# New order lists for TensorE, ScalarE, VectorE and GpSimd in a two-layer audio tower, with the same instructions

**Profile.** How to read it: one execution, slowest core, us unless ns; L and a number is a source line. 1 busy time by engine, 2 the same in 40 slices (tenths; PEclk the granted TensorE clock), 3 DMA queues, 4 the chain that set the end, 5 groups by cost and what they waited for, 6 DMA issues and landing times.

```text
span 346.8 us, 5322 instructions; the slowest of 8 cores (342.2 to 346.8 us)
## 1 busy us (share of the span) xinstructions
PE 310.0 (89%) x1964; PEld 252.0 (73%) x1964; DVE 215.3 (62%) x637; ACT 185.5 (53%) x387; POOL 79.9 (23%) x106
## 2 busy tenths in 40 slices
...
DMA packets 3330, 7.57 MB, mean 22 GB/s; under 512 B 428, under 2 KB 2408, under 8 KB 3048
## 3 DMA queue, kind: packets, MB, share of 16 engines
...
...
## 4 chain that ended last, share of the span: by engine, by line
PE 59%; DVE 23%; ACT 8%; POOL 3%; DMA 2%; issue 2%; SPq 1%; DVEq 0%
PE PC L993 7%; DVE MX L1357 6%; PE P L906 5%; PE P L742 5%; PE P L890 4%; ACT ET L1112 3%; PE P L681 3%; PE P L867 3%; PE P L752 3%; PE P L993 3%; DVE KZ L1341 3%; PE P L682 3%; PE P L683 3%; PE P L708 3%; PE P L780 2%; DMA XX<-in_x 2%
## 5 line engine op out<-in xcount | busy, mean ns | idle before, releaser
L1357 DVE TENSOR_REDUCE MX<-P 124x1 f32<-124x367 f32 x96 | 44.4, 530 | 2.4 <-PE P L867 2.1
L1112 ACT ACTIVATE ET<-P 124x372 f32<-124x372 f32 (+1 forms) x96 | 39.8, 496 | 6.6 <-PE P L906 5.3
L993 PE MATMUL PC<-W,G 128*124 128x128 f32 x288 | 37.4, 273 | 0.3 <-ACT G L1141 0.3
L993 PEld LDWEIGHTS PC<-W,G 128*124 128x124 f32 x288 | 35.9, 186 | 2.0 <-ACT G L1141 1.1
L1141 ACT ACTIVATE G<-PC,C 128x372 f32<-128x372 f32 x48 | 26.9, 574 | 17.3 <-PE PC L683 17.1
L906 PE MATMUL P<-Q,KZ 128*124 128x372 f32 (+1 forms) x96 | 32.5, 394 | 2.4 <-DVE Q L1368 1.3
L867 PE MATMUL P<-KZ,Q 128*124 128x372 f32 x96 | 32.3, 406 | 0.1
L607 POOL TENSOR_TENSOR smA<-smA,POWER 124x3 f32<-124x3 f32 (+1 forms) x12 | 12.2, 1021 | 83.0 <-DVE smA L1264 59.5
L641 POOL TENSOR_TENSOR smB<-smB,POWER 124x3 f32<-124x3 f32 x8 | 7.2, 897 | 97.1 <-DVE smB L1173 97.1
L1446 DVE SCALAR_TENSOR_TENSOR HC<-PC,CB,HC 124x128 f32<-124x128 f32 x72 | 20.7, 344 | 12.1 <-PE PC L993 11.7
L906 PEld LDWEIGHTS P<-Q,KZ 128*124 128x124 f32 (+1 forms) x96 | 16.5, 183 | 15.9 <-ACT ET L1112 10.1
...
## 6 DMA issues: line engine op xcount, KB each, us to landing
...
```

The costliest lines, as they stand in the source:

```text
L993: mm = pe.matmul(tm((e + 1) % 2, k.PC)[:, c, :], chunk(k.G1[:, (2 * e + j) % 4, :], c), w("w2", 2 * e + j), start=(j == 0), stop=(j == 1))
L1112: s.activation(l.ET[0:rows, h % ET_HEADS, k, :], l.P[0:rows, st_bank(i), 0:NT], ACT.Exp, scale=FACTOR).then_inc(l.exp1.sem, 1)
L1357: v.tensor_reduce(l.MX[:, u // CH, u % CH:u % CH + 1], l.P[0:TP, (1 + u) % 3, 0:L], AX.X, ALU.max)\
```

**Old kernel.**

| what | before |
|---|---|
| median of 3 runs (lowest to highest) | 348.73 us (347.13 to 349.69) |
| the profiled execution's own time | 348.63 us |
| its span on the slowest core, core 3 | 346.8 us |
| spans of the 8 cores | 342.2 to 346.8 us |
| busy: PE, PEld | 310.0 us (89%), 252.0 us (73%) |
| busy: DVE, ACT, POOL | 215.3 us (62%), 185.5 us (53%), 79.9 us (23%) |
| mean granted clock of core 3 | 0.970 |
| share of the chain that ended last | PE 59%, DVE 23%, ACT 8%, POOL 3% |

**Task.**

```python
def tok(x):                       # 9 taps, Lout = 367 tokens of 128
    wnorm = sqrt(max(window_sum(x * x), 0))
    scale = where(wnorm < 1, 1, 1 / (wnorm + EPS))
    v = conv(x, kernel) * scale
    y = tanh(max(|v|, EPS) * LAM_HALF) * sign(v)
    return relu(y + bias)
def attn0(x):                     # one head of 128
    embs = relu(x @ We1.T + be1) @ We2.T + be2
    K, Q = split(relu(x @ Wk1.T + bk1) @ Wk2.T + bk2)
    return softmax(Q @ K.T) @ embs
def ffn0(x):                      # the token's expert is fixed by its place; hidden 512
    x_attn = (layernorm(x) * ln_g + ln_b) @ attn_w.T + attn_b + x
    y = gelu(x_attn @ fc1[e].T + fc1_b[e]) @ fc2[e].T + fc2_b[e]
    return gelu(y @ next_w.T + next_b)
def attn1(x):                     # 8 heads of 16
    q, k, v = split(x @ qkv_w.T + qkv_b)
    return (softmax(q @ k.T / 4) @ v) @ out_w.T + out_b
def ffn1(x):                      # 8 experts of 256, top 2 of the router's softmax
    comb = top2(softmax(x @ Wr.T + br))
    return sum_e comb[e] * (gelu(x @ W1[e] + b1[e]) @ W2[e] + b2[e])
h = tok(x)
for f in (attn0, ffn0, attn1, ffn1):
    h = h + f(layernorm(h))
```

**Change tried.** Only the four lists in `ORDER` differ; no generator, buffer, semaphore, wait or transfer does. Cut to the places spoken of here (every list also has other, mostly neighbouring, swaps up to its end; `...` marks what is left out):

```diff
 ORDER = {
     "gpsimd": """
-        b0.presets a1.window a0.window a0.root a0.rstd1 a1.root a0.split_fc1 a1.rstd1 b1.presets b0.split_qk
-        c0.split_w1 a0.rstd2 a1.rstd2 b0.rstd1 b0.qk0 b1.rstd1 b0.qk1 b1.qk0 b0.qk2 b0.qk3 b1.qk1 b1.qk2 b1.qk3
+        a1.window a0.window a0.root a0.rstd1 a1.root b0.presets a1.rstd1 b0.split_qk b1.presets c0.split_w1
+        a0.split_fc1 a0.rstd2 a1.rstd2 b0.rstd1 b0.qk0 b0.qk1 b1.rstd1 b1.qk0 b0.qk2 b0.qk3 b1.qk1 b1.qk2 b1.qk3
...
     "tensor": """
-        a0.window a0.conv a0.conv/1 a0.conv/2 a1.window a1.conv a1.conv/1 a0.turn1 a1.conv/2 a0.hid0 a0.hid0/e
+        a0.window a0.conv a0.conv/1 a1.window a0.conv/2 a1.conv a1.conv/1 a1.conv/2 a0.turn1 a0.hid0 a0.hid0/e
         a0.hid1 a0.hid1/e a0.hid2 a0.hid2/e a0.hid3 a0.hid3/e a0.queries a0.queries/1 a0.queries/2 a0.queries/3
-        a1.turn1 a0.keys a0.keys/1 a0.keys/2 a1.hid0 a1.hid0/e a1.hid1 a1.hid1/e a1.hid2 a0.keys/3 a0.emb
-        a0.emb/1 a1.hid2/e a0.emb/2 a1.hid3 a0.scores a1.hid3/e a1.queries a1.queries/1 a1.queries/2
+        a0.keys a0.keys/1 a1.turn1 a0.keys/2 a0.keys/3 a0.emb a0.emb/1 a0.emb/2 a1.hid0 a1.hid0/e a1.hid1
+        a1.hid1/e a1.hid2 a1.hid2/e a1.hid3 a1.hid3/e a0.scores a1.queries a1.queries/1 a1.queries/2
...
-        b0.qk2 b0.qk2/k b0.qk3 b0.qk3/k b0.values b1.turn1 b1.qk0 b1.qk0/k b0.s0 b0.s0/1 b0.s1 b0.s1/1 b0.s2
+        b0.qk2 b0.qk2/k b0.qk3 b0.qk3/k b1.turn1 b0.values b0.s0 b0.s0/1 b1.qk0 b1.qk0/k b0.s1 b0.s1/1 b0.s2
...
     "vector": """
...
-        b0.norm1 b0.scale1 b0.bias b0.turn1 a1.fc2 a1.last a1.result b1.norm1 b0.qk0 b0.qk1 b1.scale1 b0.qk2
-        b1.bias b1.turn1 b0.qk3 b0.values b0.s0 b0.s0/1 b0.s1 b0.s1/1 b0.s2 b0.s2/1 b0.s3 b0.s3/1 b0.s4 b0.s4/1
+        b0.norm1 b0.scale1 b0.bias b0.turn1 a1.fc2 a1.last a1.result b0.qk0 b1.norm1 b0.qk1 b1.scale1 b1.bias
+        b0.qk2 b1.turn1 b0.qk3 b0.values b0.s0 b0.s0/1 b0.s1 b0.s1/1 b0.s2 b0.s2/1 b0.s3 b0.s3/1 b0.s4 b0.s4/1
...
```

More of the change, by code:

```diff
@@ L96 @@
     "tensor": """
-        a0.window a0.conv a0.conv/1 a0.conv/2 a1.window a1.conv a1.conv/1 a0.turn1 a1.conv/2 a0.hid0 a0.hid0/e
+        a0.window a0.conv a0.conv/1 a1.window a0.conv/2 a1.conv a1.conv/1 a1.conv/2 a0.turn1 a0.hid0 a0.hid0/e
         a0.hid1 a0.hid1/e a0.hid2 a0.hid2/e a0.hid3 a0.hid3/e a0.queries a0.queries/1 a0.queries/2 a0.queries/3
-        a1.turn1 a0.keys a0.keys/1 a0.keys/2 a1.hid0 a1.hid0/e a1.hid1 a1.hid1/e a1.hid2 a0.keys/3 a0.emb
-        a0.emb/1 a1.hid2/e a0.emb/2 a1.hid3 a0.scores a1.hid3/e a1.queries a1.queries/1 a1.queries/2
-        a1.queries/3 a1.keys a1.keys/1 a0.probsT a1.keys/2 a1.keys/3 a0.attend a0.attend/1 a0.attend/2 a1.emb
+        a0.keys a0.keys/1 a1.turn1 a0.keys/2 a0.keys/3 a0.emb a0.emb/1 a0.emb/2 a1.hid0 a1.hid0/e a1.hid1
+        a1.hid1/e a1.hid2 a1.hid2/e a1.hid3 a1.hid3/e a0.scores a1.queries a1.queries/1 a1.queries/2
+        a1.queries/3 a1.keys a1.keys/1 a1.keys/2 a0.probsT a1.keys/3 a0.attend a0.attend/1 a0.attend/2 a1.emb
         a1.emb/1 a1.emb/2 a1.scores a0.turn2 a1.probsT a0.attn a1.attend a1.attend/1 a1.attend/2 a0.fc1_0
@@ L104 @@
         a1.fc1_2 a1.fc1_3 a1.fc2 a1.fc2/1 b0.turn1 a1.fc2/2 a1.fc2/3 b0.qk0 a1.last b0.qk0/k b0.qk1 b0.qk1/k
-        b0.qk2 b0.qk2/k b0.qk3 b0.qk3/k b0.values b1.turn1 b1.qk0 b1.qk0/k b0.s0 b0.s0/1 b0.s1 b0.s1/1 b0.s2
[L106 to L110, removed]
+        b0.qk2 b0.qk2/k b0.qk3 b0.qk3/k b1.turn1 b0.values b0.s0 b0.s0/1 b1.qk0 b1.qk0/k b0.s1 b0.s1/1 b0.s2
+        b0.s2/1 b0.s3 b0.s3/1 b0.s4 b0.s4/1 b0.s5 b0.s5/1 b0.s6 b0.s6/1 b1.qk1 b0.s7 b0.s7/1 b0.s8 b1.qk1/k
+        b0.s8/1 b1.qk2 b0.s9 b0.s9/1 b1.qk2/k b0.s10 b0.s10/1 b1.qk3 b0.s11 b0.s11/1 b1.qk3/k b1.values b0.maxT
+        b1.s0 b0.st0 b0.st0/1 b0.st0/2 b0.st1 b0.st1/1 b1.s0/1 b0.st1/2 b0.st2 b0.st2/1 b0.st2/2 b0.st3 b1.s1
+        b0.st3/1 b1.s1/1 b0.st3/2 b1.s2 b0.st4 b1.s2/1 b0.st4/1 b0.st4/2 b1.s3 b1.s3/1 b1.s4 b0.av0 b1.s4/1
+        b1.s5 b1.s5/1 b0.av0/1 b0.av0/2 b0.st5 b1.s6 b0.st5/1 b1.s6/1 b1.s7 b0.st5/2 b1.s7/1 b0.st6 b1.s8
         b0.st6/1 b1.s8/1 b0.st6/2 b1.s9 b0.st7 b1.s9/1 b1.s10 b0.st7/1 b0.st7/2 b1.s10/1 b1.s11 b1.s11/1 b0.av1
-        b0.av1/1 b0.av1/2 b1.maxT b0.ctx b1.st0 b1.st0/1 b1.st0/2 b0.ctxT b1.st1 b1.st1/1 b0.proj b1.st1/2
+        b0.av1/1 b0.av1/2 b1.maxT b0.ctx b1.st0 b1.st0/1 b1.st0/2 b0.ctxT b1.st1 b1.st1/1 b1.st1/2 b0.proj
         b1.st2 b1.st2/1 b1.st2/2 b1.st3 b1.st3/1 b1.st3/2 b1.st4 b1.st4/1 b1.st4/2 b1.av0 b1.av0/1 b1.av0/2
@@ L115 @@
         b1.st6/2 c0.first b1.st7 b1.st7/1 b1.st7/2 b1.av1 b1.av1/1 b1.av1/2 a2.turn1 b1.ctx c0.combT a2.hid0
[L116 to L144, removed]
@@ L145 @@
-        c2.e7 c2.e7/1 c2.e7/2 c3.e7 c3.e7/1 c3.e7/2
+        a2.hid0/e b1.ctxT c0.bias c0.p0 b1.proj a2.hid1 a2.hid1/e c0.e0 a2.hid2 a2.hid2/e a2.hid3 a2.hid3/e
+        c0.e0/1 a2.queries a2.queries/1 c0.e0/2 c0.q0 a2.queries/2 a2.queries/3 c0.p1 c0.e1 a3.window a3.conv
+        a3.conv/1 c0.e1/1 a3.conv/2 a2.keys c0.e1/2 a2.keys/1 a2.keys/2 a2.keys/3 a2.emb a2.emb/1 c0.q1 a2.emb/2
+        a3.turn1 c0.p2 c0.e2 c0.e2/1 c0.e2/2 a3.hid0 a3.hid0/e a3.hid1 a3.hid1/e a3.hid2 a3.hid2/e a3.hid3
+        a3.hid3/e a2.scores c0.q2 c0.p3 a3.queries a3.queries/1 a3.queries/2 a3.queries/3 a2.probsT a3.keys
@@ new lines @@
+        a3.keys/1 a3.keys/2 a3.keys/3 a3.emb a3.emb/1 a3.emb/2 c0.e3 a3.scores c0.e3/1 c0.e3/2 a2.attend
+        a2.attend/1 a2.attend/2 c0.q3 a3.probsT c0.p4 c0.e4 c0.e4/1 c0.e4/2 a3.attend a3.attend/1 a3.attend/2
+        a2.turn2 c0.q4 c0.p5 a2.attn c0.e5 c0.e5/1 c0.e5/2 c0.q5 a2.fc1_0 a2.fc1_1 a2.fc1_2 a2.fc1_3 a2.fc2
+        c0.p6 c0.e6 c0.e6/1 c0.e6/2 c0.q6 a2.fc2/1 a2.fc2/2 a2.fc2/3 a3.turn2 c0.e7 c0.e7/1 c0.e7/2 a2.last
+        a3.attn c1.turn2 c1.router a3.fc1_0 a3.fc1_1 c1.first a3.fc1_2 a3.fc1_3 a3.fc2 a3.fc2/1 a3.fc2/2
@@ new lines @@
+        c1.combT b2.turn1 a3.fc2/3 c1.bias c1.p0 b2.qk0 a3.last b2.qk0/k c1.e0 c1.e0/1 c1.e0/2 b2.qk1 c1.q0
+        b2.qk1/k b2.qk2 c1.p1 c1.e1 c1.e1/1 c1.e1/2 c1.q1 b2.qk2/k b2.qk3 c1.p2 c1.e2 c1.e2/1 c1.e2/2 b3.turn1
+        b2.qk3/k b2.values c1.q2 c1.p3 b2.s0 b2.s0/1 b3.qk0 c1.e3 b3.qk0/k c1.e3/1 b2.s1 b2.s1/1 b2.s2 c1.e3/2
+        c1.q3 b2.s2/1 b2.s3 b2.s3/1 b3.qk1 c1.p4 b2.s4 c1.e4 b2.s4/1 b2.s5 c1.e4/1 b2.s5/1 b2.s6 c1.e4/2 b2.s6/1
+        b2.s7 c1.q4 b2.s7/1 b3.qk1/k b3.qk2 b2.s8 c1.p5 c1.e5 c1.e5/1 b2.s8/1 b2.s9 b2.s9/1 c1.e5/2 c1.q5 b2.s10
@@ new lines @@
+        b3.qk2/k b3.qk3 b2.s10/1 b2.s11 b2.s11/1 b3.qk3/k c1.p6 c1.e6 c1.e6/1 c1.e6/2 c1.q6 b2.maxT b3.values
+        b3.s0 b2.st0 b2.st0/1 b3.s0/1 b2.st0/2 b2.st1 b2.st1/1 b2.st1/2 b3.s1 b3.s1/1 b2.st2 b2.st2/1 b3.s2
+        b2.st2/2 b3.s2/1 b2.st3 b3.s3 b2.st3/1 b2.st3/2 b3.s3/1 b3.s4 b2.st4 b2.st4/1 b3.s4/1 b2.st4/2 b3.s5
+        b3.s5/1 b3.s6 b2.av0 b3.s6/1 b3.s7 b3.s7/1 b2.av0/1 b3.s8 b3.s8/1 b2.av0/2 b3.s9 b2.st5 b3.s9/1 b2.st5/1
+        b3.s10 b3.s10/1 b2.st5/2 b2.st6 b3.s11 b3.s11/1 b2.st6/1 c1.e7 b2.st6/2 b2.st7 b3.maxT b2.st7/1 b2.st7/2
@@ new lines @@
+        b3.st0 b3.st0/1 b3.st0/2 b2.av1 b2.av1/1 b3.st1 b3.st1/1 b3.st1/2 b2.av1/2 b3.st2 b3.st2/1 b3.st2/2
+        b2.ctx b3.st3 b3.st3/1 b3.st3/2 b3.st4 b2.ctxT b3.st4/1 b3.st4/2 b2.proj b3.av0 b3.av0/1 b3.av0/2 b3.st5
+        b3.st5/1 c1.e7/1 b3.st5/2 c1.e7/2 b3.st6 b3.st6/1 b3.st6/2 b3.st7 c2.turn2 b3.st7/1 b3.st7/2 c2.router
+        b3.av1 b3.av1/1 c2.first b3.av1/2 c2.combT b3.ctx c2.bias c2.p0 b3.ctxT c2.e0 c2.e0/1 c2.e0/2 c2.q0
+        b3.proj c2.p1 c2.e1 c2.e1/1 c2.e1/2 c2.q1 c2.p2 c2.e2 c3.turn2 c2.e2/1 c2.e2/2 c2.q2 c3.router c2.p3
@@ L146 @@
+        c2.e3 c2.e3/1 c2.e3/2 c3.first c2.q3 c2.p4 c2.e4 c3.combT c2.e4/1 c2.e4/2 c3.bias c2.q4 c3.p0 c3.e0
+        c3.e0/1 c3.e0/2 c3.q0 c2.p5 c2.e5 c3.p1 c3.e1 c3.e1/1 c3.e1/2 c3.q1 c2.e5/1 c2.e5/2 c3.p2 c3.e2 c3.e2/1
+        c3.e2/2 c3.q2 c2.q5 c3.p3 c3.e3 c3.e3/1 c3.e3/2 c3.q3 c2.p6 c3.p4 c3.e4 c3.e4/1 c3.e4/2 c3.q4 c2.e6
+        c2.e6/1 c3.p5 c3.e5 c3.e5/1 c3.e5/2 c3.q5 c2.e6/2 c2.q6 c3.p6 c3.e6 c3.e6/1 c3.e6/2 c3.q6 c2.e7 c2.e7/1
+        c2.e7/2 c3.e7 c3.e7/1 c3.e7/2
     """.split(),
@@ L148 @@
         a0.split_hid a0.tanh a0.turn1 a1.tanh a0.hid0 a0.hid0/e a0.hid1 a0.hid1/e a0.hid2 a0.hid2/e a0.hid3
-        a0.hid3/e a1.turn1 a1.hid0 a1.hid0/e a1.hid1 a1.hid1/e a1.hid2 a0.queries a0.keys a1.hid2/e a1.hid3
-        a1.hid3/e a0.exp a0.probsT a0.probsT/2 a1.queries a1.keys a1.exp a0.turn2 a0.turn2/1 a1.probsT
+        a0.hid3/e a0.queries a0.keys a1.turn1 a1.hid0 a1.hid0/e a1.hid1 a1.hid1/e a1.hid2 a1.hid2/e a1.hid3
+        a0.exp a0.probsT a0.probsT/2 a1.hid3/e a1.queries a1.keys a1.exp a0.turn2 a0.turn2/1 a1.probsT
         a1.probsT/2 a0.fc1_0 a0.fc1_1 a0.fc1_2 a0.fc1_3 a1.turn2 a1.turn2/1 a0.gelu a1.fc1_0 a1.fc1_1 a1.fc1_2
@@ L154 @@
         b0.st1/2 b0.st2 b0.st2/1 b0.st2/2 b0.st3 b0.st3/1 b0.st3/2 b0.st4 b0.st4/1 b0.st4/2 b0.av0 b0.st5
-        b0.st5/1 b0.st5/2 b0.st6 b0.st6/1 b0.st6/2 b0.st7 b0.st7/1 b0.st7/2 b0.av1 b1.st0 b1.st0/1 b0.ctxT
-        b1.st0/2 b1.st1 b1.st1/1 b1.st1/2 b1.st2 b1.st2/1 b1.st2/2 b1.st3 b1.st3/1 b1.st3/2 b1.st4 b1.st4/1
```

(34 more changed lines are left out.)

16 lines of the change are left out of this document (10 added, 6 removed).

**Forecast.** The prediction took PE to bound the kernel, busy for 310.0 of 346.8 us, so only its idle time could be won. Sum: 348.7 - 1.3 - 0.4 - 0.7 + 1.4 - 0.5 = 347.2 us, range 343.5 to 350.5.

**Effect.** New time over old: 1.0111, so slower.

The changed kernel takes 351.72 us (median of 4 runs, 351.13 to 353.81) against 348.72 us (347.13 to 349.69): the ratio is 1.0111, with a 95% interval of 1.0082 to 1.0141. It is 3.0 us slower with the same 5322 instructions.

The account below looks back on a forecast made before the run.

Parts of the forecast that it names:

- The new list puts the weight split there: PE's 1.30 us wait at 33.50 us behind GpSimd's second memsets: split there, two key steps first on PE, minus 1.3 us.
- The first memsets: First buffer set's memsets, now just before 22 us, hold a small DVE operation and ScalarE's tanh behind it: plus 1.4 us.
- Ten convolution matmuls ahead of the transposes: At PE's 3.6 us wait at 21.9 us, ten matmuls move ahead but the chain stays: at most minus 0.4 us.
- Scores ahead of batch 1's queries: At PE's 2.3 us wait for XLb, scores now stand ahead, with DVE nearly full there: minus 0.7 us.
- The swaps from 100 us on: From 100 us on, they should fill gaps of 0.1 to 0.7 us: together minus 0.5 us.
- The way to a slower time that the prediction named: Both memset groups hold up DVE on the first batch's chain, 2 to 4.4 us; later swaps bring nothing: near 351.5 us.

Follow-up runs that it names:

- the old opening and the new rest: Kernel before, all four lists kept up to the end of convolution, attention 0 and FFN 0 of batches 0 and 1, as changed behind; 346.47 us, ratio 0.9949.

**Why the prediction was wrong.**

The prediction was 347.2 us, a small gain, with 0.14 for slower by over 1%. Measured were 351.7 us. It had read the mechanism correctly from the trace before: GpSimd's memsets (28.95 to 33.37 us) stretched three normalisation operations of VectorE from 0.9 to 4.41 us, and PE waited for them. It then went wrong in these terms.

- **Main cause, and the step that failed: "The new list puts the weight split there", minus 1.3 us.** It took the memsets to be gone from beside the normalisation of batch 1 and the split to be harmless. Neither holds. The memsets of the second buffer set still follow the split without a gap, and the split holds VectorE as well: with both groups of memsets out of the way, the three operations still took 3.96 us beside the split alone. Together the two made them 8.03 us, and PE waited 3.4 us for them in the mean over the cores (1.2 before), in spite of the two steps of the keys that now come first. With GpSimd's new list as the only change the kernel took 357.2 us against 348.5; with GpSimd's old list put back into the changed kernel it took 348.3 us. In the changed kernel, moving both groups of memsets back to GpSimd's idle first 11 us gave 345.35 us, 6.4 us less than the change, and undid 6.2 of the 6.7 us that were lost by the first transposes of attention 1. That is the main cause of the measured slowdown.
- **A term that the prediction put at nothing: TensorE's clock behind the waits.** Up to the first scores of attention 0 PE spent 9.8 us at the lower of its two levels (1.2 GHz) instead of 3.4 before, and was idle for 8.6 us instead of 5.3. With GpSimd's old list put back the two were 4.3 and 4.5 us. At the lower level 128x372 matmuls start every 0.31 us instead of 0.17, so the 5.5 us that the list added at that level are worth about 2.5 us (an estimate) of the 7.0 us by which it delayed these scores.
- **The first memsets, plus 1.4 us: right in mechanism, too small.** They made two operations on 3 numbers a partition take 0.88 and 1.49 us instead of 0.16 and 0.17, and ScalarE, then PE, waited, PE for 0.6 to 2.0 us a core. Put back to the front alone (350.2 us), they brought the first transposes of attention 1 forward by 2.7 us.
- **Ten convolution matmuls ahead of the transposes, minus 0.4 us: not seen.** PE's wait for batch 0's normalisation shrank from 3.5 to 1.4 us in the mean over the cores, but another of 1.4 us, for VectorE's low half of the transposed tile, is now open behind it, and the wait for the window sums grew from 0.3 to 1.0 us.
- **Scores ahead of batch 1's queries, minus 0.7 us: not there.** With the old opening and the new rest, the stretch from the first transposes of attention 1 to the third of its scores matmuls, ahead of which both orders have the same work, took 15.7 us, in the kernel before 15.4 and in the changed kernel 15.6. The wait moved ahead of the transposes of batch 1.
- **The swaps from 100 us on, minus 0.5 us: too small, and not for the reason given.** In the changed kernel 3.2 us are won between that third scores matmul and the last expert matmul into PC (6.9 to 3.7 us late). PE's gaps there are not filled: its idle time rose from 8.0 to 9.0 us a core. Its time at the lower level fell from 9.7 to 1.3 us. How much of the gain is the clock's stays open: two kernels with the new order there that differed by 2.8 us at the lower level differed by only 0.3 us in time.

The way to a slower time that the prediction named, both memset groups holding up VectorE on the chain of the first batches, is what happened, and the split of the weights was part of the block. That its 351.5 us lies so near the measured 351.7 is luck: it reckoned with a hold-up of 2 to 4.4 us in all and with nothing from the later swaps. In fact 7.5 us were lost by the scores of attention 0, and the later gain hid about half of it.
